# Attention followed by a gated feed-forward on eight cores: where a lower tile's normalised rows are turned, and when its norm's small operations are queued

## What was changed

In the rounds i = 6, 5 and 4, turn_x1 of the previous lower tile moves from behind the first part of the exponential into the values loop, at step i - 2. The third projection of the lower tile moves ahead of the first two turns of probabilities, as it already stands in round 7. The hook that runs norm_a moves from step i - 1 to step i, which is behind the last turned chunk; norm_b stays at step i + 1. No operation is added or removed. Round 7 is left as it is.

```diff
         exp_part(i, 0)
         if prev is not None:
-            turn_x1(lo + 1)
             turn_z(prev)
         for h in range(1, len(exp_cuts(i))):
             exp_part(i, h)
 
         project(lo, 0, 0)
         project(lo, 1, 1)
-        if prev is None:
-            project(lo, 2, S_BANKS[ns % 2])
+        project(lo, 2, S_BANKS[ns % 2])
         turned[i] = [turn_p(i, c, True) for c in ((i, i - 1) if i < NT - 1 else (i - 1, i - 2))]
-        if prev is not None:
-            project(lo, 2, S_BANKS[ns % 2])
         project(lo, 3, S_BANKS[(ns + 1) % 2])
         stats(lo, (0, 1, 2, 3))
         if prev is None:
             values(i, {i - 1: lambda: norm_a(3)})
             norm_b(3)
         else:
-            values(i, {i - 1: lambda lo=lo: norm_a(lo), i + 1: lambda lo=lo: norm_b(lo)})
+            values(i, {i - 2: lambda lo=lo: turn_x1(lo + 1), i: lambda lo=lo: norm_a(lo),
+                       i + 1: lambda lo=lo: norm_b(lo)})
```

## The program it belongs to

```python
Q = x @ WQ.T + bQ
K = tile(x @ WK.T + bK, 4);  V = tile(x @ WV.T + bV, 4)   # 4 groups of 128, tiled to 2048
scores = where(causal, -inf, Q @ K.T)
Z = softmax(scores) / sqrt(128) @ V
x = layernorm(x + Z @ proj)
h = silu((x @ gate_w.T) * gate_s) * ((x @ up_w.T) * up_s)
x = layernorm(x + (h @ down_w.T) * down_s)
```

## Baseline

| what | before |
|---|---|
| time, median of 3 runs | 1301.84 us (1301.44 to 1302.23) |
| profiled execution: time / span of its slowest core | 1301.53 us / 1300.0 us |
| TensorE busy (share of the span) | 1261.7 us (97%) |
| VectorE busy | 330.0 us (25%) |
| ScalarE busy | 173.1 us (13%) |
| GpSimd busy | 73.9 us (6%) |
| chain that ended last, share on TensorE | 93% |
| granted TensorE clock, slowest core | 0.993 |

### Its profile

The page is one execution under the profiler, slowest core; times in us unless marked ns, Lnnn a source line. Parts: engine busy times, 40 slices in busy tenths (PEclk is TensorE's granted clock), DMA queues, the critical chain, the costliest instruction groups (busy, mean ns, idle before and its releaser), DMA issues.

```text
span 1300.0 us, 15301 instructions; the slowest of 8 cores (1294.6 to 1300.0 us)
## 1 busy us (share of the span) xinstructions
PE 1261.7 (97%) x6316; PEld 591.3 (45%) x6316; DVE 330.0 (25%) x537; ACT 173.1 (13%) x269; POOL 73.9 (6%) x140
## 2 busy tenths in 40 slices
PE   4999999899999999999999999999999999999997
PEld 1444445555444444444444444444444444444444
DVE  0044434555775011111101101110110030030435
ACT  0100002234454110110111011011010000000001
POOL 2110010000000000001000000000000000000000
PEclk8999999999999999999999999999999999999999
DMA  9999999774873643555974534534405347464544
GB/s 146 170 253 269 235 198 265 181 177 110 215 207 118 116 80 65 85 91 87 166 123 71 90 67 76 86 66 80 82 1 112 69 79 146 72 147 81 117 122 191
DMA packets 33748, 166.10 MB, mean 128 GB/s; under 512 B 3984, under 2 KB 4112, under 8 KB 20240
## 3 DMA queue, kind: packets, MB, share of 16 engines
q0 software_dynamic: 19584, 96.48, 45.1%
q1 hardware_dynamic: 13808, 67.30, 15.5%
q10 hardware_dynamic: 288, 1.34, 0.3%
HBM read 244.80 MB, written 16.78 MB: 201 GB/s over the span
## 4 chain that ended last, share of the span: by engine, by line
PE 93%; DMA 3%; DVE 1%; issue 1%; ACT 1%; POOL 0%; DVEq 0%; ACTq 0%; POOLq 0%
PE pb L755 47%; PE pb L938 23%; PE pb L302 7%; PE pb L297 5%; PE pb L621 2%; PE pb L503 2%; PE pb L675 2%; DMA wk<-wkd 1%; DMA xch<-xT 1%; PE pb L351 1%; DMA wkn<-wknd 1%; PE pb L366 1%; PE pb L509 1%; PE pb L453 1%; PE pb L562 1%
## 5 line engine op out<-in xcount | busy, mean ns | idle before, releaser
L755 PE MATMUL pb<-x1T,gu 128*128 128x512 bf16 x2816 | 609.1, 379 | 0.0
L755 PEld LDWEIGHTS pb<-x1T,gu 128*128 128x128 bf16 x2816 | 275.3, 98 | 331.0
L938 PE MATMUL pb<-dT,hT 128*128 128x512 bf16 (+2 forms) x1436 | 304.3, 375 | 0.4 <-DVE hT L773 0.4
L938 PEld LDWEIGHTS pb<-dT,hT 128*128 128x128 bf16 x1436 | 140.1, 98 | 164.8 <-issue 0.9
L773 DVE SCALAR_TENSOR_TENSOR hT<-pb,usc,sil 128x512 bf16<-128x512 f32 x88 | 66.1, 751 | 515.8 <-PE pb L755 515.8
L767 ACT ACTIVATE sil<-pb,gsc 128x512 f32<-128x512 f32 x88 | 60.5, 687 | 513.0 <-PE pb L755 512.9
L297 PE MATMUL pb<-xch,wk 128*128 128x512 bf16 x384 | 89.8, 396 | 17.7 <-DMA xch<-xT 17.6
L302 PE MATMUL pb<-wv,xch 128*128 128x512 bf16 x448 | 98.2, 379 | 0.0
L966 DVE SCALAR_TENSOR_TENSOR y<-pb,dsb 128x512 f32<-128x512 f32 x32 | 22.1, 692 | 216.0 <-PE pb L938 215.7
L297 PEld LDWEIGHTS pb<-xch,wk 128*128 128x128 bf16 x384 | 38.6, 101 | 67.7 <-issue 26.7
L302 PEld LDWEIGHTS pb<-wv,xch 128*128 128x128 bf16 x448 | 43.7, 98 | 52.4
(11 more groups left out here) (98 smaller groups left out, 457.2 us busy)
## 6 DMA issues: line engine op xcount, KB each, us to landing
gu<-gud POOLq DMA_DIRECT2D x46, 1024.0 KB, 10.2
dT<-dnd POOLq DMA_DIRECT2D x44, 512.0 KB, 6.3
stg<-wqd SPq DMA_DIRECT2D x16, 1024.0 KB, 24.1
stg<-prd SPq DMA_DIRECT2D x16, 1024.0 KB, 9.1
xch<-xT POOLq DMA_DIRECT2D x31, 512.0 KB, 17.5
y<-xq SPq DMA_DIRECT2D x8, 1024.0 KB, 10.4
x1fd<-y SPq DMA_DIRECT2D x8, 1024.0 KB, 6.6
x1r<-x1fd SPq DMA_DIRECT2D x4, 2048.0 KB, 14.5
```

The costliest lines, as they stand in the source:

```text
L755: tm = P.pe(lambda e, ct=ct: e.matmul(bank[bk][:], gu[s][:, w, ct, :], x1T[tch][:, ct, :], start=(ct == 0), stop=(ct == CT - 1)), [tg, bf[ ...
L938: return P.pe(lambda e: e.matmul(bank[tt if bk is None else bk][:, 0:hi - lo], hT[tt // 4][:, it, (tt % 4) * 128:(tt % 4 + 1) * 128], dT[s ...
```

## On the chip

The kernel needs nearly the same time, 0.19% less.

The kernel after takes 1300.09 us (median of 20 runs), the kernel before 1302.38 us beside it (20 runs). The ratio is 0.9981 with a 95% interval of 0.9973 to 0.9989: faster by 0.19%, some 2.5 us. Both kernels also have executions in which the cores of one die run at a lower clock; the ratio leaves them out.

A forecast was written before the change was run, and what follows sets the result against it. TensorE was taken to bound the kernel (busy 97% of the span), so only its waits could bring gain. The terms 2.0 + 1.0 - 0.3 = 2.7 us gave 1299.2 us, range 1298.0 to 1301.0 us.

The forecast's parts named there:

- The rival of the prediction: Rounds 6, 5, 4: moved x1 copies hold up probabilities' copies or banks over a microsecond each, giving 1302.5 us; no separate chance.
- the first term: First turn of probabilities, rounds 6, 5, 4: three TensorE waits for ScalarE's x1 copy go, gaining 2.0 us.
- the second term: Round 4: TensorE's 0.96 us wait for the last turned chunk's copy behind ScalarE's logarithm goes, counted as 1.0 us.
- 0.3 us back: Round 4: TensorE's wait for x1b of tile 0 at its transposes grows from 0.22 to about 0.5 us.

## Review

### Why the prediction was right in the time and wrong in whose gain it is

**The time.** A gain of 2.7 us was forecast, to 1299.2 us. Measured were 1300.09 us and about 2.5 us less than before (ratio 0.9981, 0.9973 to 0.9989). The place and the size of the removed waits were right: three waits of 2.0 us in all for the copy of x1T on ScalarE and one of about 1.0 us for a copy behind the logarithm are not in the profile after. The feed-forward's projections behind them took 621.5 us in both kernels, so what was gained was kept. That the sum came so close is partly luck. Where nothing else waits, the rounds are 2.95 us shorter and not 2.7 us; the last 0.2 us are in no wait that the profile names. A late load, which the sum did not hold, takes 0.75 us of that back in the mean of the cores. The rival of the prediction, that the moved x1 copies hold up those of the probabilities, did not come about: no wait of TensorE for them is left.

**The main cause is the place of the third projection.** Moved ahead of the first two turns of probabilities with nothing else changed, it gave 1299.44 us, ratio 0.9981 (0.997 to 0.9991), and shortened the stretch from the last matmul of round 7 to the first of the feed-forward from 62.95 us to 60.73 us in the mean of the cores. The whole change gives 60.75 us. The waits at the first turn of probabilities go because TensorE now has 2.75 us of projections in front of it instead of 1.89 us.

**The step that was too coarse: the first term, 2.0 us, was put down to both moves together.** The prediction said that no copy of x1T would stand in front of the turned probabilities any more, and that the third projection would cover the exponential; it priced neither alone. The turn's move does not remove these waits, the projection's does. With the turn moved and the projection left behind, the stretch was 62.15 us: of the 2.0 us of waits for x1T, 1.9 us came back as waits for the first part of the exponential. The profile before named one releaser for that wait, the copy of x1T, which ended last. In round 4 of the kernel before, on the slowest core, the projections and the part of the exponential ahead of the copy stood so:

```profile
349.38 1.89 PE L675 MATMUL pb<-pjs,zT 128*128 128x512 bf16 x8
...
349.62 1.15 ACT L540 ACTIVATE upp<-usc__82,nmx 128x1024 bf16<-128x1024 f32 x1 [4.46 <-DVE nmx L521]
...
350.77 1.00 ACT L728 ACTIVATE x1T<-pb 128x1024 bf16<-128x1024 bf16 x1
```

TensorE was through with the projections at 351.27 us, after the exponential (350.77 us) and before the end of the copy (351.77 us). The turn's 1.06 us of transposes stood ahead of the projections. With the turn moved they are gone from there too, so TensorE would come at about 350.2 us (an estimate from these rows), ahead of the exponential. Moving the turn took away the named releaser and, with it, the work that had covered the next one; a third projection in front covers both.

**The step that failed: the second term, 1.0 us, was put down to the norm's move.** The prediction let the logarithm stand behind the last turned chunk, and counted 1.0 us for it and 0.3 us back. The move of the norm alone left the time where it was (ratio 1.0, 0.999 to 1.001; stretch 62.91 us). It removed the wait behind the logarithm, and the wait for x1b of tile 0 grew from 0.22 us to 1.34 us, since statistics, logarithm, norm and rounding kept their times. With the turn and the projection moved and the norm left in place, the stretch was also 60.0 us on the cores that wait for nothing else, the same as with the norm moved. The net 0.7 us of this term was there, but the turn's move brought it. Two waits on one chain must be summed as one: what counts is when the chain's last link lets TensorE go.

**What the turn's move brings.** With the projection moved, the turn's move takes the stretch from 60.7 us to 60.0 us where nothing else waits. The turn now stands between TensorE's work on the values and the end of the statistics, so the chain to x1b costs TensorE less. With the norm left in place the wait at the values shrank from 0.96 us to 0.24 us and the one for x1b stayed at 0.22 us; with the norm moved too, the first is gone and the second is 0.5 us, as forecast. Either way 0.7 us are gained. In the mean of the cores of the whole change (60.75 us) this 0.7 us does not show, for the reason that follows.

**What was missing: the load of x.** The prediction's sum held no term for a transfer. TensorE and VectorE come to the addition of x for tile 0 earlier than before, and the load of x does not: it is issued when a store of 1 MB has ended, at 339.35 us after and 339.25 us before on the slowest cores (over the cores 36.3 to 38.2 us behind the last matmul of round 7 after, and 36.1 to 37.5 us before). On six of eight cores the copies of the turned probabilities then stand behind additions that wait for it, and TensorE waits 0.2 to 1.3 us. That the load is late because of the weight loads was shown: with two of four weight loads issued later, the wait for the store fell from 14.7 us to 5.3 us on core 7, and from 12.9 to 14.8 us to 4.9 to 7.6 us over all cores, and the stretch was 60.0 us on every core. The Trainium skill says on the page "DMA: Bandwidth & Descriptors", section "Issuing engines are not separate DMA queues", that transfers started by different engines run on the same 16 DMA engines and interleave; the store was issued by SyncE and the weights by GpSimd, and these 14.7 and 5.3 us agree. The same run took 1301.87 us, ratio 0.9997 (0.9987 to 1.0006). In its profile the late weight loads lie beside the next store, the load of x for tile 6 behind it comes late, and TensorE waits up to 2.1 us: what one tile was spared, the next one paid. That explains only part of the time; by the profile it should still be some 1.8 us below the kernel before, and the rest of the loss stays open.

**What stays open.** The time of the slowest of eight cores varies by a microsecond or more between executions, from work ahead of this stretch: the last matmul of round 7 starts at 296.7 to 302.4 us on the cores before. So whether the whole change is better or worse than the projection's move alone (ratios 0.9981 and 0.9981) is not settled by the times; the stretches, from one profiled execution of each, are equal in the mean, with the whole change at 60.0 us on two cores and 61.5 us on its worst, and the projection's move alone at 60.7 or 60.8 us on all. In the same way it stays open whether moving the norm costs something: with the turn and the projection moved and the norm left in place the mean was 60.36 us, ratio 0.9985 (0.9975 to 0.9995).

### What to carry to other kernels

A wait in a profile names the releaser that came last. Before it is counted as gain, look for what ended just ahead of it, and for the work that would leave the front of the wait together with its cause. Here more independent work in front of the wait was worth more than removing one of its causes. Waits of the bounding engine that hang on one chain are worth only what the chain's end comes sooner. And when an engine gets faster, look at the transfers whose issue does not move with it, here a load that follows a store.

### What was not expected of the hardware

On core 7 a store of 1 MB was waited for 14.7 us with four weight loads of 1 MB issued 12 us before it, and 5.3 us with two (over the cores 12.9 to 14.8 us, and 4.9 to 7.6 us). The eight cores, with the same program, meet such a load at different times: the stretch had a spread of 1.5 us over the cores after the change and 0.1 us before.
